# Four graph layers over eight graphs on one core: the order of the first and last stage, and the first adjacency loads in sequence

## What was changed

Six edits, all in orders and places.

1. Loads: POOL issues half 0 of adjacency 0 alone; after the bias it waits until that has landed, issues half 1, waits again, and issues adjacency 1.
2. First stage: cast_q comes ahead of the first mask rows. In the first score tile PE does both products first and then the masks. ACT makes one row of graph 1's mask after xT instead of before the widening. cast_x and cast_q of graph 1 come after layer1_out 0 and 1 with their statistics.
3. In the last stage POOL waits for normed[1] (both halves of x2) before the diagonals.
4. Last stage: head 0's s_j row has a ring slot (`sjb`) and comes before `turn_largest`; `sj` and `spread_largest` follow. ACT makes step tile 0 before the exponentials (`factors`) and turns out sjT after them. Head 0's sums go to Z.
5. All 32 tiles of C in the last stage are made by step and minimum; `minussi` goes.
6. `turn_largest` waits for x2T's copy, the first step of a stage for `steepsi`, layer 3's first use of Z in the last stage for head 0's sums to be read.

```diff
         else:
-            seq += of(n - 1, ("wh", 0), ("wh", 1), ("sj", 0))
+            seq += of(n - 1, ("wh", 0), ("wh", 1), ("sjb", 0), ("sj", 0))
         for t in range(T):
...
         masks, c = [("mask", 0), ("mask", 1)], [("c", h) for h in range(H)]
-        seq += of(n - 1, *(masks + c if n < NB else c[:1] + masks + c[1:]))
+        seq += of(n - 1, *(masks + (c if n < NB else c[1:])))
         seq += of(n, ("out1", 0)) + of(n + 1, ("xT", 0)) + of(n, ("out1", 1)) + of(n - 1, ("out3", 0)) \
...
     every_tile = [(h, t) for h in range(H) for t in range(T)]
-    STEP_TILES = {"full": every_tile, "last": [(h, t) for h, t in every_tile if t % 4 != 3]}
+    STEP_TILES = {"full": every_tile, "last": every_tile}
     ROWS = {"full": [0, 1, 2, 3], "last": [1, 2, 3]}
...
         steepsi = sb("steepsi", [P, T, H], F32)
-        minussi = sb("minussi", [P, T, H], F32)
         meanvar = sb("meanvar", [P, 4, T, 3], F32)
...
         mloc_made = sem("mloc_made")
-        minussi_made = sem("minussi_made")
+        steepsi_made = sem("steepsi_made")
         mloc_turned = sem("mloc_turned")
...
             return ring[PLACE[name, g.base, k] % SLOTS]
+        def slot_of_head(kind, o, h):
+            return Z if kind == "last" and h == 0 else slot("c", o, h)
         def quarters(slot_):
...
         def _(pool):
-            def load_adj(g):
+            def load_adj(g, halves=range(2)):
                 n = g.base
-                for k in range(2):
+                for k in halves:
                     ts = slice(4 * k, 4 * k + 4)
...
                                base=0, pattern=[[-1, P]], channel_multiplier=1).then_inc(ident_made, 1)
-            load_adj(Graph(0))
-            load_adj(Graph(1))
+            load_adj(Graph(0), [0])
             pool.memset(powers[:, :, 0], -0.5).then_inc(pool_init, 1)
...
                     bias_x0(g)
+                if kind == "first":
+                    pool.wait_ge(adj_in[0][0], 16)
+                    load_adj(g, [1])
+                    pool.wait_ge(adj_in[0][1], 16)
+                    load_adj(Graph(1))
                 if kind == "last":
+                    pool.wait_ge(normed[1], o.count(2, 2))
                     add_diagonal(kind, o)
...
                 elif name == "sj":
-                    if kind == "last":
-                        act.wait_ge(sjb_full, 1)
-                        act.activation(sjrow[:, 0, :], whole(Z), ACT.Copy).then_inc(sjb_read, 1)
                     take(kind, g, name, k, sjT, whole(src)[0:H, :]).then_inc(read[name], 1)
-                    if kind == "last":
-                        factors(g)
             def factors(o):
...
                     act.wait_ge(c_made, o.count(H * T, was_h * T + was_t + 1))
+                if n == 0:
+                    act.wait_ge(steepsi_made, o.count(1, 1))
                 if t == 0 and h in ROWS[kind]:
...
                     for name, k, tiles in (("x2T", 0, [4]), ("wh", 0, []), ("wh", 1, [5]), ("sj", 0, [6, 7])):
+                        if kind == "last" and name == "sj":
+                            act.wait_ge(sjb_full, 1)
+                            act.activation(sjrow[:, 0, :], whole(slot("sjb", o, 0)), ACT.Copy).then_inc(sjb_read, 1)
+                            step_tile(kind, o, 0)
+                            factors(o)
                         take_group(kind, o, name, k)
...
                             make_maskb(g, tiles)
-                made = 0
+                made = 1 if kind == "last" else 0
                 if kind != "last":
...
                                 sum_row(2 * n + 1)
-                            else:
+                            elif n < 7:
                                 make_maskb(Graph(1), [n - 4])
...
                         take_group(kind, following, name, 0)
-                        make_maskb(following, ([4], [5], [6, 7])[n])
+                        make_maskb(following, ([3, 4], [5], [6, 7])[n])
                     return
...
                 dve.tensor_reduce(mloc[:, :], si.rearrange("p t h -> p h t"), AX_X, ALU.max).then_inc(mloc_made, 1)
-                dve.tensor_scalar(steepsi[:, :, :], si, STEEP, None, ALU.mult)
-                dve.tensor_scalar(minussi[:, :, :], si, -1.0, None, ALU.mult).then_inc(minussi_made, 1)
+                dve.tensor_scalar(steepsi[:, :, :], si, STEEP, None, ALU.mult).then_inc(steepsi_made, 1)
             def top_si(kind, o):
...
                 for t in tiles:
-                    if (h, t) in STEP_TILES[kind]:
-                        n = STEP_TILES[kind].index((h, t))
-                        dve.wait_ge(step_made, o.count(H * T, n + 1))
-                        dve.tensor_tensor(c_of[:, t, :], steps[:, n % STEPS, :], adjs[o.parity][:, t, :], ALU.min)\
-                            .then_inc(c_made, 1)
-                    else:
-                        if h in ROWS[kind]:
-                            dve.wait_ge(sj_in[h % 2], rows_in(kind, o, h))
-                        else:
-                            dve.wait_ge(sjb_read, 1)
-                            dve.wait_ge(minussi_made, o.count(1, 1))
-                        dve.scalar_tensor_tensor(c_of[:, t, :], sjrow[:, h % 2, :], minussi[:, t, h:h + 1],
-                                                 adjs[o.parity][:, t, :], ALU.is_ge, ALU.mult).then_inc(c_made, 1)
+                    n = STEP_TILES[kind].index((h, t))
+                    dve.wait_ge(step_made, o.count(H * T, n + 1))
+                    dve.tensor_tensor(c_of[:, t, :], steps[:, n % STEPS, :], adjs[o.parity][:, t, :], ALU.min)\
+                        .then_inc(c_made, 1)
             def context(g, k):
...
                 n = outs(h, k)
-                sums = by_tile(slot("c", o, h))[:, ts, :]
+                sums = by_tile(slot_of_head(kind, o, h))[:, ts, :]
                 if n == 0:
...
                     cast_x(g)
+                    cast_q(g)
                     make_first_maskb(0)
-                    cast_q(g)
                 finish = g.base > 1
...
                 more = following.base < NB
-                if more:
+                if kind == "full" and more:
                     cast_x(following)
...
                     norm_stats(1, g, x2, k)
+                    if kind == "first":
+                        (cast_x, cast_q)[k](following)
                 if kind == "full" and more:
...
                 norm_apply(1, g, x2, 0)
-                if more:
+                if kind == "full" and more:
                     cast_q(following)
...
                     was, of, j = SEQ[n - SLOTS]
-                    if was == "out3":
+                    if was == "sjb":
+                        pe.wait_ge(sjb_read, 1)
+                    elif was == "out3":
                         pe.wait_ge(y_made[3], Graph(of).count(2, j + 1))
...
                 else:
-                    if kind == "last":
-                        pe.wait_ge(read["agg3"], o.count(2))
-                        for c in range(2):
-                            last = pe.matmul(Z[:, c, :], wext[:, D + H:D + H + 1].broadcast_to([P, P]),
-                                             x2T[:, c * 512:(c + 1) * 512], start=True, stop=True)
-                        last.then_inc(sjb_full, 1)
                     s = claim("sj", o, 0)
...
                     last.then_inc(full["sj"], 1)
+            def head_zero_inputs(o):
+                sjb = claim("sjb", o, 0)
+                for c in range(2):
+                    last = pe.matmul(sjb[:, c, :], wext[:, D + H:D + H + 1].broadcast_to([P, P]),
+                                     x2T[:, c * 512:(c + 1) * 512], start=True, stop=True)
+                last.then_inc(sjb_full, 1)
             def turn_largest(kind, o):
-                if kind == "last":
-                    pe.wait_ge(sjb_read, 1)
-                else:
-                    if o.base > 0:
-                        pe.wait_ge(read["agg3"], o.count(2))
-                    pe.wait_ge(read["agg1"], o.count(2, 2))
+                pe.wait_ge(read["x2T"], o.count(1, 1))
                 pe.wait_ge(mloc_made, o.count(1, 1))
...
                 s = claim("st", g, n)
-                for j in range(2):
+                first = kind == "first" and n == 0
+                def mask(j, start, stop):
                     kt = 2 * (n % 4) + j
-                    if kind == "first" and n == 0 and j == 0:
-                        pe.wait_ge(dve_init, 1)
                     if n % 4 == 0 and j == 0:
...
                     for q in range(4):
-                        pe.matmul(s[:, j, q * P:(q + 1) * P], maskb[:, 4 * c + q, kt * P:(kt + 1) * P],
-                                  ident16[:, :], start=q == 0, stop=False, skip_group_check=True)
-                    last = pe.matmul(s[:, j, :], xT[:, kt * P:(kt + 1) * P], qT[:, c * 512:(c + 1) * 512],
-                                     start=False, stop=True, skip_group_check=True)
```

(33 more changed lines are left out.)

## The computation

```python
x = layernorm(x + L0(x, adj))   # masked softmax attention, one head of 128
x = layernorm(x + L1(x, adj))   # (adj / row sum) @ x @ W.T + b, leaky ReLU
x = layernorm(x + L2(x, adj))   # 4 heads: softmax over i of leaky(s_i + s_j) where adj > 0
x = layernorm(x + L3(x, adj))   # d_i (adj + I) d_j @ x @ B, d = rsqrt(row sum + 1)
```

## Where the time went without the edit

| | us |
|---|---|
| median of 3 runs | 891.36 (889.5 to 893.33) |
| profiled execution | 891.38 |
| its span | 889.6 |
| PE busy | 826.2 (93%) |
| DVE busy | 711.1 (80%) |
| ACT busy | 613.7 (69%) |
| POOL busy | 300.1 (34%) |

### Its profile

How to read it: one execution, slowest core, us unless ns; L and a number is a source line. 1 busy time by engine, 2 the same in 40 slices (tenths; PEclk the granted TensorE clock), 3 DMA queues, 4 the chain that set the end, 5 groups by cost and what they waited for, 6 DMA issues and landing times.

```text
span 889.6 us, 25379 instructions
## 1 busy us (share of the span) xinstructions
PE 826.2 (93%) x10856; PEld 679.5 (76%) x10856; DVE 711.1 (80%) x1651; ACT 613.7 (69%) x732; POOL 300.1 (34%) x311
## 2 busy tenths in 40 slices
PE   5987999999999999999999999999999999983885
PEld 3576689857997589967998579976898579972884
DVE  3436777988979887988979888897979889786984
ACT  2574586787859775896758777697868878566641
POOL 2022432326413442326413362235223263134501
PEclk9898999999999999999999999999999999996897
DMA  9905116480377415491375603692264902930100
GB/s 180 157 25 95 49 49 103 71 175 13 97 98 125 114 49 92 66 180 48 96 99 97 141 12 98 86 171 68 72 92 87 182 2 73 134 59 25 58 18 24
DMA packets 166464, 77.40 MB, mean 87 GB/s; under 512 B 136624, under 2 KB 154160, under 8 KB 166352
## 3 DMA queue, kind: packets, MB, share of 16 engines
q1 hardware_dynamic: 156864, 58.48, 33.9%
q0 software_dynamic: 8448, 16.78, 10.7%
q10 hardware_dynamic: 1040, 0.52, 0.2%
HBM read 54.66 MB, written 4.33 MB: 66 GB/s over the span
## 4 chain that ended last, share of the span: by engine, by line
PE 79%; DVE 12%; issue 3%; ACT 3%; POOL 0%; POOLq 0%; DVEq 0%
PE ring L1301 20%; PE ring L1247 13%; PE Z L1269 12%; PE Z L1318 12%; PE ring L1282 9%; PE ring L1245 3%; PE ring L1334 2%; PE ring L1183 2%; DVE ring L793 2%; PE ring L1212 2%; DVE cmat L848 2%; PE ring L1167 1%; DVE x L884 1%; DVE x L981 1%; DVE meanvar L877 1%
## 5 line engine op out<-in xcount | busy, mean ns | idle before, releaser
L666 ACT ACTIVATE steps<-sjrow,steepsi 128x1024 bf16<-128x1024 f32 x248 | 266.3, 1138 | 96.3 <-DVE cmat L848 74.4
L848 DVE TENSOR_TENSOR cmat<-steps,adj 128x1024 f16<-128x1024 bf16 x180 | 153.8, 899 | 34.7 <-PE ring L1301 21.8
L1301 PE MATMUL ring<-vparts,cmat 128*128 128x66 bf16 x4416 | 145.0, 194 | 17.3 <-DVE vparts L996 7.7
L1301 PEld LDWEIGHTS ring<-vparts,cmat 128*128 128x128 f16 x4416 | 142.4, 98 | 18.9 <-issue 8.6
L1269 PEld LDWEIGHTS Z<-vv,probs 128*128 128x128 f32 x1024 | 123.1, 192 | 21.4 <-issue 17.2
L1247 PE MATMUL ring<-qT,xT 128*128 128x512 f32 x256 | 139.5, 627 | 0.0
L1269 PE MATMUL Z<-vv,probs 128*128 128x129 f32 x1024 | 123.4, 275 | 0.0
L682 ACT ACTIVATE probs<-ring 128x1024 f32<-128x1024 f32 x64 | 65.4, 1021 | 70.6 <-PE ring L1247 69.7
L490 POOL TENSOR_SCALAR vareps<-meanvar 128x4 f32<-128x4 f32 x64 | 13.6, 212 | 281.5 <-DVE meanvar L877 281.5
L1282 PE MATMUL ring<-vparts,adj 128*128 128x132 bf16 x1536 | 94.0, 222 | 0.0
L1282 PEld LDWEIGHTS ring<-vparts,adj 128*128 128x128 f16 x1536 | 93.3, 96 | 0.1
(11 more groups left out here) (131 smaller groups left out, 1334.8 us busy)
## 6 DMA issues: line engine op xcount, KB each, us to landing
adj<-in_adj_dram POOLq DMA_DIRECT2D x16, 1024.0 KB, 12.9
sjrow<-sj_rows SPq DMA_DIRECT2D x31, 512.0 KB, 4.0
out_dram<-x SPq DMA_DIRECT2D x16, 256.0 KB, 2.4
x<-in_x_dram SPq DMA_DIRECT2D x7, 512.0 KB, 4.2
adjT<-adj SPq DMA_TRANSPOSE x64, 3.4
cmat<-adj SPq DMA_TRANSPOSE x56, 4.5
x<-in_x_dram ACTq DMA_DIRECT2D x1, 512.0 KB, 4.3
small<-in_a_dram SPq DMA_DIRECT2D x1, 128.0 KB, 11.3
```

The costliest lines, as they stand in the source:

```text
L666: act.activation(steps[:, n % STEPS, :], sjrow[:, h % 2, :], ACT.Relu, bias=steepsi[:, t, h:h + 1], scale=STEEP).then_inc(step_made, 1)
L848: dve.tensor_tensor(c_of[:, t, :], steps[:, n % STEPS, :], adjs[o.parity][:, t, :], ALU.min)\
L1301: last = pe.matmul(s[:, jt, 0:VW], c_of[:, t, jt * P:(jt + 1) * P], vparts[:, t, h, part, :], start=t == 0 and part == 0, stop=t == T - 1 ...
```

## Forecast, written ahead of the run

PE was taken to bound the full stages, leaving gains only at the ends, where PE waits. Start 1.8, graph 0 to 1 3.0 and last stage 5.0 made 9.8: 891.4 - 9.8 = 881.6 us, range 877 to 886.5.

## Measured

The edit saved 1.1% of the run time.

The changed kernel takes 881.04 us (median of 6 runs, 879.62 to 882.23) against 891.19 us for the kernel before beside it (6 runs): ratio 0.9886, 95% interval [0.9869, 0.9903]. The forecast was 881.6. The profiled execution took 881.51 us, a span of 879.7. So the total is right. Its parts are not: the start came out with the wrong sign, 4.5 us short of its term. A gain that stood only in a rival (2.7 us), part of an order that counted for more than forecast (0.4), and 1.4 us near the end that nobody forecast made up for it. That they add up to the same is luck.

A forecast was written before the change was run, and what follows sets the result against it.

The forecast's parts named there:

- Start, loads: First stage: half 1 of adjacency 0 lands 9.1 us after its issue, at L = 23.8 (22.9 to 27.7).
- D: Start: half 1 crowded out by the transposes starting with it, 27.9 us after its issue; time 900.4; chance 0.09.
- Start, order: First stage: first score tile at 24.3, second at 26.5; 1.8 us gained, ends -3.5 and +4.
- rival A: The start gives nothing: half 1 late or second tile at low clock; times 882.2, 884.4 or 886.9; chance 0.22.
- (a): Last stage: POOL's diagonal additions come after DVE's four scalings, not beside them; 1.6 us gained, ends 1.2 to 1.7.
- Graph 0 to 1: Between graphs 0 and 1: layer1_out(0) no longer behind cast_x, x2's transposes start earlier; 3.0 us gained (2.1 to 3.5).
- Full stages: The seven full stages: 0 gained or lost, covered by PE's full queue.
- C: More than counted: half 0 lands earlier, or PE keeps its clock in the last stage; 880.3 to 877.9; chance 0.12.
- (b): Last stage: head 0's row ahead of turn_largest, step tile 0 before the exponentials; 0.5 us gained (0 to 1).
- (c): Last stage: eight tiles a graph go from DVE compare to ACT step plus DVE min; 1.2 us, ends 0 and 2.5.
- (d): Last stage: head 0's sums live in Z, so head 1 needs no read of them; 1.7 us gained.
- Rival B: The last stage is paced by ACT or by POOL's splits beside DVE; time 884.2; chance 0.12.

The follow-up runs named there:

- The filled gap: Changed kernel plus 14 unused 512-column matmuls on PE in the gap before the second score tile: 876.68 us, ratio 0.9854 to the kernel before.

## Review

### Why the total was right and the start wrong

**Start, loads: wrong.** The failed step is the choice of 9.1 us for half 1 "near the 8.2, since the eight weights are nearly in and what is new beside it are adjacency 0's first four transposes". Those transposes are the price: 10.8 us with them, 8.2 without. The upper end of my bounds held it, the value did not. The evidence that misled me is in the argument against D: before, loads and transposes ran together and the transposes gave way. But those loads had been queued at 1.69, long before the first transpose at 14.66. In the changed kernel the order is turned round, transposes at 15.07, half 1 at 15.35. Both experiments that put half 1 ahead of or apart from the transposes have it in by 22.9, and D's "they gave way, the loads did not" holds in these runs only for loads queued ahead of the transposes. D's mechanism was thus real, with 2.6 us where I gave it 18.8.

**Start, order: half right.** The first tile was forecast for 24.3 and was there at 24.49, and the fourth row maximum is what the second waits for. But "nearer the high clock, since the second tile now follows on more PE work than the first did" failed: PE idled 4.15 us and not 1.6, and the tile ran at 0.50. With mask rows at 23.8 and the full clock the eighth exponential would have stood near 54.4 (23.8 + 30.58), a lead of 2.3, of which I had taken 1.8. From that lead 2.4 us of late mask rows (26.16 for 23.8) and 2.6 us of clock make the -2.67: rival A, between its -1.0 at L = 25.2 and its far end of -3.5. The filled gap shows that the clock was the second half of it. The first row maximum came 1.0 us earlier than before and not 1.5, since half 0 was in 0.4 later and the cast of q took 1.00 us for 0.69. Of A's two causes of a late half, the descriptors fell: with the transposes held back, POOL issued at 14.65, within DVE's mask rows (14.38 to 16.00), and the half still landed in 8.2 us. What shows is on DVE's side: four mask rows take 1.62 us beside an issue and 1.43 without.

The rule of the Trainium skill that I had cited for A (SBUF — State Buffer, "Who interferes with whom") speaks of an exclusive lock on the ports that DVE and GpSimd share. By that rule the issue could have been held; no run here shows the landing delayed by it. Where DVE and POOL both compute, in part (a), the trace agrees that DVE can be held up: its four scalings take 2.78 us beside POOL's addition and 1.11 alone, while that addition takes 2.26 and 2.27.

**Graph 0 to 1: right**, 3.1 for 3.0, and 2.9 when undone.

**Full stages: right** within 0.1. Single stages differ by more than that: before, the one from 432.37 to 535.17 took 102.8 us where the others take 101.8 to 102.5.

**Last stage (a): right in its place, too small.** The stall cost 1.67 us on DVE as costed, and the collision with layer3_out did not reach PE. But the low clock came and went with the gap, and C's "up to 2.4" was not added: the 16 matmuls behind the transposes take 2.09 us, and 3.97 where the gap is back, and to the exponentials the lead grew by another 3.1. Undoing this one wait returns 4.35 of the 4.8, 1.67 and 2.7. That I left the 2.7 outside the sum, with the same window before me, was the second mis-sized term. With the 0.4 of (b) and the 1.4 that nothing ties to the change it covers the 4.5 us of the start: the forecast total was met by luck.

**(b), (c), (d): right, (b) somewhat small**, 1.6 for 1.7 and 1.85 for 1.7. Of the 1.6, which count from the exponentials, (c) is 1.1 by its own run. That leaves (b) 0.5, and 0.4 more ahead of the exponentials: about 0.9 where I had 0.5, within its ends of 0 and 1. Rival B fell: ACT's steps hold up a tile of DVE by 0.35 us at most beyond 825, and heads 1 to 3 follow each other on PE without a gap.

What stays open: what sets the clock in the last aggregation and the run of head 0, whose lengths differ between executions of the same stage; how much of the 2.7 us another execution of the kernel before would have shown; and by how much the products-first order loses in the time beside serial loads.

### What to carry to other kernels

A load that is held back to be alone is not alone if something else was waiting for the same event: ask what is released together with it and stands in the queues first. A gap of PE costs its length and can cost the work behind it at half speed as well, so price both, and look at the granted clock of the window that follows. Compare two traces at fixed landmarks: a right total can be errors that cancel. And measure a stretch from the event that starts it, such as a landing, since landings scatter from one execution to the next by more than some of the effects.

### What the runs showed of the hardware

- A 1 MB half landed 8.2 us after its issue with nothing queued before it, 10.3 to 10.9 us (eight kernels) with DMA transposes issued 0.3 us earlier, and 9.6 us when issued 1.5 us ahead of the transposes and behind half 0. The halves that were queued long before the transposes each took some 5 us more from issue to landing than the one before, beside the transposes too.
- TensorE's granted clock after a gap before the second tile of the start: 3.37 to 4.87 us of idling (five kernels), then 0.50 (1.2 GHz); 0.43 to 1.77 us (six kernels), then 1.00 (2.4 GHz). In the last stage, in the window of the earlier trace rows: 0.50 us and 1.00; 1.60 and 2.16 us and 0.63. The gap alone doesn't decide it; what else does was not tested.
- Four DVE scalings took 1.11 us alone, and 2.78 and 2.79 beside a POOL addition of 2.26 us. Four mask rows took 1.43 us alone and 1.62 beside the issue of a half.
- Landing times scatter between executions of kernels with the same start: half 0 was in by 13.96 in one, and at 15.07 in another.
